# One-column memsets in front of some steps' first part sum on VectorE, counted against every 128th instruction

**Profiler page.** One profiled execution on the slowest core, in us unless ns is written; L12 is line 12 of the kernel. 1 busy time (PEld: TensorE's weight loads), 2 busy tenths in 40 slices (PEclk: granted clock), 3 DMA queues, 4 the chain that ended last, 5 costly groups with the idle time before them and its releaser, 6 DMA issues.

```text
span 2225.6 us, 157400 instructions
## 1 busy us (share of the span) xinstructions
PE 2058.2 (92%) x62504; PEld 1949.8 (88%) x62504; DVE 2073.1 (93%) x17923; ACT 1295.5 (58%) x8721; POOL 332.0 (15%) x785
## 2 busy tenths in 40 slices
PE   8999999999999999999999999999999999999997
PEld 8888888888888888888888888888888888888886
DVE  8999999999999999999999999999999999999998
ACT  5555555555555555555555555555555555555555
POOL 3111111111111111111111111111111111111110
PEclk9999999999999999999999999999999999999996
DMA  1000000000000000000000000000000000000000
GB/s 55 24 23 14 23 20 18 23 14 23 24 14 23 19 19 24 14 23 23 14 23 14 23 23 14 23 19 18 23 14 24 23 14 23 14 24 23 14 18 13
DMA packets 20748, 45.74 MB, mean 21 GB/s; under 512 B 2608, under 2 KB 2608, under 8 KB 20016
## 3 DMA queue, kind: packets, MB, share of 16 engines
q1 hardware_dynamic: 19584, 35.66, 5.0%
q10 hardware_dynamic: 432, 0.02, 0.0%
HBM read 18.89 MB, written 16.78 MB: 16 GB/s over the span
## 4 chain that ended last, share of the span: by engine, by line
DVE 46%; PE 40%; ACT 8%; issue 6%; DMA 0%; POOLq 0%; DVEq 0%; ACTq 0%
PE set_bank L315 39%; DVE aux_bank L500 15%; DVE aux_bank L510 14%; ACT aux_bank L385 8%; DVE arg_s L510 6%; DVE aux_s L510 4%; DVE hist L447 4%; DVE hist L453 3%; PE in_bank L269 0%; PE set_bank L269 0%; PE set_bank L278 0%; DMA wz_whole<-wz_dram 0%; DVE xpart L442 0%; DVE aux_s L500 0%; DVE zpart L476 0%
## 5 line engine op out<-in xcount | busy, mean ns | idle before, releaser
L315 PE MATMUL set_bank<-hist,wh_part 128*128 128x24 bf16 x49152 | 1406.2, 173 | 148.7 <-DVE hist L453 9.7
L315 PEld LDWEIGHTS set_bank<-hist,wh_part 128*128 128x128 bf16 x49152 | 1307.2, 96 | 246.7 <-DVE hist L453 244.3
L385 ACT ACTIVATE aux_bank<-aux_bank 128x8 f32<-128x8 f32 x3072 | 497.8, 162 | 872.3 <-DVE aux_bank L500 872.1
L500 DVE TENSOR_REDUCE aux_bank<-set_bank 128x8 f32<-128x24 f32 x3072 | 588.2, 191 | 140.8 <-PE set_bank L315 125.5
L269 PE MATMUL in_bank<-xpart,wz_part 128*128 128x128 bf16 x9072 | 670.0, 217 | 0.0
L453 DVE TENSOR_TENSOR hist<-hist 128x8 f32<-128x8 f32 x4092 | 613.3, 160 | 0.0
L447 DVE TENSOR_TENSOR hist<-hist 128x8 f32<-128x8 f32 x4092 | 583.1, 163 | 0.0
L269 PEld LDWEIGHTS in_bank<-xpart,wz_part 128*128 128x128 bf16 x9072 | 516.7, 96 | 0.0
L510 DVE TENSOR_TENSOR_SCAN aux_bank<-aux_bank,zu 128x16 f32<-128x16 f32 x2048 | 392.1, 191 | 2.6 <-issue 2.2
L391 ACT ACTIVATE hist<-aux_bank 128x8 f32<-128x8 f32 x2048 | 355.5, 174 | 2.9 <-DVE aux_bank L510 2.5
L224 POOL TENSOR_TENSOR zpart<-zpart 128x128 f32<-128x128 f32 x504 | 200.8, 398 | 866.1 <-DVE zu L457 444.8
(11 more groups left out here) (33 smaller groups left out, 230.6 us busy)
## 6 DMA issues: line engine op xcount, KB each, us to landing
xpart<-x_dram SPq DMA_DIRECT2D x64, 256.0 KB, 3.1
y_dram<-ybuf SPq DMA_DIRECT2D x64, 256.0 KB, 2.1
wz_whole<-wz_dram SPq DMA_DIRECT2D x4, 256.0 KB, 4.4
wh_whole<-wh_dram SPq DMA_DIRECT2D x4, 256.0 KB, 5.8
alpha_s<-alpha_dram ACTq DMA_DIRECT2D x1, 2.0 KB, 3.2
hist<-h_dram ACTq DMA_DIRECT2D x1, 16.0 KB, 3.7
bias_s<-bias_dram ACTq DMA_DIRECT2D x1, 2.0 KB, 4.2
```

The source lines that it names most:

```text
L315: mm = pe.matmul(part_sets(j), w_block("h", w, j, k), upper(hist[:, before, :, cols(k)]), start=False, stop=(i == FINAL[j]), skip_group_ch ...
L385: nc.scalar.activation(gate_pairs(j)[:, 1::2], aux[j][:, SUM_AT:SUM_AT + B], ACT.Sigmoid)\
L500: dve.tensor_reduce(aux[j][:, SUM_AT:SUM_AT + B], part_sets(j).rearrange("p a c -> p c a"), AX.X, ALU.add).then_inc(pre_sum[j], 1)
```

**Starting point.**

| what | before |
|---|---|
| median of 3 runs | 2227.86 us (2227.27 to 2229.76) |
| profiled execution | 2227.55 us, span 2225.6 us |
| VectorE busy | 2073.1 us, 93% of the span, 17923 instructions |
| TensorE matmul busy | 2058.2 us, 92% |
| ScalarE busy | 1295.5 us, 58% |
| chain that ended last | VectorE 46%, TensorE 40%, ScalarE 8%, issue 6% |
| granted TensorE clock | 0.989 |

**Task.**

```python
Wh, Wz = W[:, :D], W[:, D:]
leak = 1.0 - alpha
def step(h, z_t):
    gate = sigmoid(h @ Wh.T + z_t @ Wz.T + b)
    h_new = tanh(h * leak + gate * z_t)
    return h_new, h_new
y = x + scan(step, cond_1024, x)
```

**Change tried.** The build script now counts VectorE's instructions. `dve_size` says how many a step has: 18, and one or two more where a piece of input is split. `place` is the number of instructions so far, so `(EDGE - place) % REFILL` is the position in the step at which a multiple of 128, moved by a constant, falls. For each step without `split_x` the least number of pads, 0 to 11, is chosen that keeps this position out of 4 to 8 in that step and in the steps with `split_x` that follow it directly. A pad is a memset of one column of a tile that nothing reads, issued on VectorE ahead of `sum_sets(0, now)`. Positions by the order of the program: 0 to 2 the first three sums, 3 and 4 the first mix with a wait of its own, 5 the fourth sum, 6 and 7 the second and third mix, 8 the first second-part split.

```diff
+    REFILL, EDGE, BEFORE, LATE, MOST = 128, 63, 43, (4, 5, 6, 7, 8), 12
+    def splits_x(step):
+        return BLK // 4 <= step % BLK < 3 * BLK // 4 and step < T - 2 * BLK
+    def dve_size(step):
+        q, r = divmod(step % BLK, PIECE)
+        return 18 + (splits_x(step) and (1 + (q == 2 or r == 0)))
+    def dve_pads():
+        def late(step, place):
+            count = 0
+            while True:
+                count += (EDGE - place) % REFILL in LATE
+                place += dve_size(step)
+                step += 1
+                if step == T or not splits_x(step):
+                    return count
+        out, place = [], BEFORE
+        for step in range(T):
+            n = 0 if splits_x(step) else min(range(MOST), key=lambda n: (late(step, place + n), n))
+            out.append(n)
+            place += n + dve_size(step)
+        return out
...
+        spare = sb("spare", [P, MOST], fp32)
...
+            pads = dve_pads()
...
                     now = t + slot
                     end = last and slot == BODY - 1
+                    for n in range(pads[now]):
+                        dve.memset(spare[:, n:n + 1], 0.0)
```

**After the run.** About level: a run takes 0.37% less time than it did.

The changed kernel takes 2220.15 us (median of 7 runs, 2217.40 to 2221.16), the kernel before 2228.65 us (7 runs, 2227.27 to 2229.76). The ratio is 0.9963, with a 95% interval of 0.9953 to 0.9972: faster by 0.37%, or 6.2 to 10.5 us.

A forecast was written before the change was run, and what follows sets the result against it. The prediction took the recurrence as one serial loop through TensorE, VectorE and ScalarE, with VectorE pausing every 128 instructions. 2227.9 - 6 (pauses removed) + 1.5 (memsets) gave about 2223.4 us, range 2221.0 to 2226.5.

The forecast's parts named there:

- the pause and where it stands: VectorE, just after the first mix's separate wait: instruction supply pauses every 128 instructions, costing 0.34 us at position 4, 0.14 at 6.
- The eight multiples that it expected at each position: 1024 steps, 301 instructions per block of 16 steps: some 150 pauses, about 8 at each position.
- gross gain of about 6 us: Pauses removed at positions 4 to 7: 8 x (0.34 + 0.24 + 0.14 + 0.04), about 6 us; position 8 costs nothing already.
- the price of the memsets: Perhaps 120 memsets on VectorE, each 72 ns or less; up to three fit into its 0.23 us wait for TensorE.
- some 15 such steps give about 1.5 us back: Steps with four or five pads, or pads right after the last input split, stick out by 0.05 to 0.3 us each.
- the pauses that were to stay: VectorE's pauses at an input split and at the sums after it remain despite the change; no size given.
- The way to the other side: Pause costs as much at position 3 as at 4, so the gain vanishes: about 2231 us; slower by over 0.2%, chance 0.05.

**Why the direction was right and the size wrong.**

**Main cause.** Where a multiple of 128 of VectorE's instructions falls directly behind a separate wait instruction, VectorE pauses and goes on only 0.42 us after that wait. There are two such places in a step: behind the wait ahead of the first mix (0.34 us added to the step directly behind it, falling to 0.03 us four positions on) and behind the one ahead of an input split (0.37 us). Before, 39 + 3 of 151 multiples fell there, 7.7 us in all; of the other 109, 107 added nothing, one fell into a stray long step, and one into the slower last steps of the loop. With the memsets none falls behind a separate wait in this way, and the medians fell by 8.5 us (interval 6.2 to 10.5). Three runs hold it up: the same counting with one constant lower, so that 48 multiples came directly behind the wait instead of ahead of it, took 2239.12 us; the 51 memsets put ahead of the loop changed nothing (2229.41 us); and with the separate wait taken over by ScalarE and no memsets the kernel took 2220.36 us.

**Right: the pause and where it stands.** The prediction read two long steps, 128 instructions apart, as a pause in instruction supply exposed behind the first mix's separate wait and shrinking by 0.1 us a position. Put in order, all steps give 0.34, 0.24, 0.14, 0.10 and 0.03 us; it had 0.34, 0.24, 0.14, 0.04 and nothing. The eight multiples that it expected at each position were 9, 5, 9, 8 and 8. Its gross gain of about 6 us was 6.6 us. That the separate wait exposes the pause was only argued then; moving the wait to the second sum showed it, as the costs moved to positions 2, 3 and 4.

**Wrong: the price of the memsets.** The step that failed is "some 15 such steps give about 1.5 us back". It took perhaps 120 memsets of up to 72 ns each, of which only three fit into the 0.23 us for which VectorE waits, and it expected some right behind an input split, where VectorE doesn't wait. There are 51, at 22 steps, at most four together and none behind an input split, and four take 0.08 us. Of the steps that end with them 19 lasted 2.14 us as ever, and three near the end of the loop 2.19 to 2.22 us, like their neighbours without memsets: the price was nothing. The duration of a memset in the profile before, 72 ns, is a span that overlaps its neighbours; what one more in a row costs is the distance from start to start. Four of 59 ns end after 0.08 us, because they start 7 to 9 ns apart. The number could have been counted from the diff: a few pads bring the multiples of 128 into places that stay harmless for many blocks, so few more are needed.

**Wrong: the pauses that were to stay.** The prediction left those at input splits and at the sums after them standing. The sums after a split never had any. Three multiples at splits had 0.37 us each, 1.1 us, and they vanished too, though the counting doesn't look at that position: its pads shift all later multiples, and none happened to fall there. That was luck: with the constant one lower four fell there.

**The sum.** 2227.9 - 6 + 1.5 gave 2223.4 us, and the range's lower end was 2221.0. Without the 1.5 us for the memsets it would have been 2221.9 us, still above what was measured; the 1.1 us of the input splits and the 0.6 us by which the pauses were sized too small are the rest. With these terms set right, 2227.9 - 6.6 - 1.1 + 0 is 2220.2 us, where 2220.15 was measured. That it fits so closely is in part luck: against the 2228.65 us of before that were measured later, 0.8 us are not accounted for, less than the interval leaves open. Eight steps in the trace before are 0.1 to 0.9 us too long without a multiple of 128 at any of the costly positions, 2.8 us together, and one step after, by 0.2 us; with the 7.7 us they make up the 10.2 us between the two traces. Such steps come in the other kernels' traces at other places. What they are was not tried.

**The way to the other side**, that the pause costs as much at position 3 as at 4, did not come about: 48 multiples stand there after, ahead of the wait, and they add nothing to their steps. But the two places lie one instruction apart, and the prediction put too low a price on missing the right one, about 2231 us: with the constant that sets the place lower by one the kernel took 2239.12 us, a loss of 11 us.

**Where the number 128 comes from.** One of the two instruction queues in the trace before, q14, moved 236 packets, 1.93 MB together or 8.2 KB each:

```profile
q14 instruction: 236, 1.93, 0.3%
```

VectorE, ScalarE, GpSimd and SyncE have 19274 + 9236 + 1561 + 204 instructions there, the separate waits counted, which is 236.5 times 128. That one packet carries 128 instructions is worked out from these counts. The Trainium skill, "Runtime: NRT & Kernel Launch", section "Instruction fetch mechanics", says that instructions are refilled in blocks of 16 KiB or 256 instructions and that crossing a block is mostly hidden. The 256 does not hold here for VectorE, where the pauses come every 128; "mostly hidden" agrees, as only 42 of 151 multiples cost time.

**What to carry to other kernels.**

In a loop that is one serial chain, look for long steps at a fixed distance in an engine's instructions, and see which instruction stands ahead of the gap: here each gap stood behind a wait that was an instruction of its own. At the first mix the mix itself already carries a wait for ScalarE. Giving that wait to another engine, which had to wait anyway, took the cause away here (2220.36 us) and needs no counting of instructions; padding did as well (2220.15 us), but hangs on one constant. To price small filler instructions, take the distance from start to start in a row of them and the idle time in front of them, not the duration of one.

**What the runs showed of the hardware.**

VectorE's pause has a fixed end. Where a multiple of 128 instructions falls directly behind a separate wait, the next instruction starts 0.416 us after that wait, in the kernel before (0.342 to 0.758 us from the step's first sum), with the wait moved to the second sum (0.014 to 0.430 us), and within 0.002 us of that at an input split (1.656 to 2.074 us). Each instruction between the wait and the multiple adds about 0.03 us. Where no separate wait stands close ahead of the multiple, the pause is not seen at all, not even at the second and third sums, which carry waits for TensorE themselves.

A likely reading is that VectorE's reader of instructions runs some way ahead and does its pause then, and that a separate wait stops it. The packets of 8,192 bytes on the queue q14 bear this out. For multiples at positions 4 to 18 of the kernel before one starts 1.44 us after the step's first sum at position 4 and 0.034 us later for each position (94 of 116 lie within 0.06 us of this line). With the separate wait 0.33 us earlier, at the second sum, the line starts at position 2 with 1.11 us and has the same slope (109 of 132). In both kernels that is 1.10 us after the separate wait where the multiple directly follows it, whenever the instructions themselves run. Where 48 multiples had been set directly behind the wait, the packet starts 0.68 us after the delayed instruction in 46 cases, so by the trace's times the gap is not a wait for that packet. What VectorE does in the 0.42 us the runs do not show.

Four one-column memsets in a row took 0.08 us, and 48 multiples of 128 right ahead of a separate wait cost nothing.
